# The front of an expert layer: gating, ranking and sorting 4096 tokens, rebuilt in one Trainium2 kernel

## What was changed

All 8 batches of x are loaded at once, into the places of expert weights that come later. In the gate matmuls the gate's weights (32 columns, 24 of them zero) are the stationary side and the turned rows move; the four row tiles of a batch go to four groups of 32 output partitions, and each batch's logits are turned back by one transpose. GpSimd normalizes two of the four tiles of a batch. The choice of experts is made per pair of batches. Ranks come from summed matmuls in bf16 in place of the prefix sums. The sort's one-hot tables are made by a few wide instructions, in bf16, and carry the row number alone; the gate's weight, scale and shift of each token are stored by DMA as 16 bytes behind its row of x in DRAM (rows are now 516 numbers), and come back with the gather. Weights are loaded behind x; those of expert 3 only after the sort, and ScalarE waits for each expert's weights while the first tiles run.

```diff
+DX = D + 4
...
+        gx = [W_all[b % 2][:, E - B // 2 + b // 2] for b in range(B)]
+        free = [W_all[m][:, LENT].rearrange("p k d -> p (k d)") for m in range(2)]
+        turned = [free[s // NB][:, (s % NB) * D:(s % NB + 1) * D] for s in range(2 * NB)]
+        at_row = free[0].bitcast(BF16).rearrange("p (t r) -> p t r", t=NT)
+        at_col = free[1][:, 0:NT * COLS].bitcast(BF16).rearrange("p (t v c) -> p t v c", t=NT, v=2)
...
+        turn_bank = [pT[:, 0], pT[:, 1], py[:, 0], py[:, 1]]
+        gate_bank = [hidden[:, n, 0:P] for n in range(2)]
+        b1_bank = hidden[:, 3, 0:E * KT]
...
+    PAIRS = B // 2
+    EACH = NT // PAIRS
+    HALF = NT // 2
+    CHUNK = 8
+    LEVELS = N // TOK
+    LENT = 3
...
+            for b in range(B):
+                sp.dma_start(gx[b], x_batches[b][:, :, 0:D]).then_inc(loaded[b], 16)
+            def load_weights(e):
+                for m in range(2):
+                    if e >= NB:
+                        sp.wait_ge(g_full, NB * (2 * (e - NB) + m + 1))
+                    sp.dma_start(W_all[m][:, e], (W1, W2)[m][e].rearrange("(k p) d -> p k d", p=P)).then_inc(
+                        loaded[weight_sem[e]], 16)
+            for e in [e for e in range(E) if e != LENT] + [LENT]:
+                if e < NB:
+                    sp.wait_ge(loaded[weight_sem[e]], 16)
+                if e == LENT:
+                    sp.wait_ge(placed, 4)
+                load_weights(e)
...
+                    if t not in ON_ACT:
+                        pool.tensor_scalar(gx[b][:, t], gx[b][:, t], rec_tok[:, NB * b + t, 1:2],
+                                           rec_tok[:, NB * b + t, 2:3], ALU.mult, ALU.add).then_inc(g_norm[1], 1)
...
+            pool.memset(rows[:], 0.0).then_inc(const_step, 1)
+            for b in range(1, B):
+                layernorm(b)
+            for half in range(2):
+                ts = slice(HALF * half, HALF * (half + 1))
+                pool.wait_ge(same_ready, half + 1)
+                pool.tensor_tensor(at_col[:, ts, 1], same_col[:, ts], t_no[:, ts].unsqueeze(2).broadcast_to([P, HALF, COLS]),
+                                   ALU.mult).then_inc(col_ready[1], 1)
+            pool.wait_ge(rec_stored, 16 * PAIRS)
+            pool.wait_ge(ids_ready, 1)
...
+            def take_turned(b, t):
+                act.wait_ge(g_full, NB * b + t + 1)
+                if b >= 2:
+                    act.wait_ge(g_gate, 2 * (b - 2) + 1)
+                act.copy(turned[NB * (b % 2) + t], turn_bank[t]).then_inc(g_copied, 1)
+            def take_gate(b):
+                act.wait_ge(g_gate, 2 * b + 1)
+                if b >= 2:
+                    act.wait_ge(g_gate, 2 * (b - 2) + 2)
+                act.copy(lgT[b % 2], gate_bank[b % 2]).then_inc(lg_copied, 1)
...
+            def store_rec(i):
+                ts = slice(EACH * i, EACH * (i + 1))
+                act.wait_ge(w_ready, i + 1)
+                with nc.allow_non_contiguous_dma("16 bytes beside each row, once"):
+                    act.dma_start(x_in.rearrange("b (t p) d -> p (b t) d", p=P)[:, ts, D:DX], rec_tok[:, ts]).then_inc(rec_stored, 16)
...
+            for b in range(B):
+                take_turned(b, 0)
+                take_turned(b, 1)
+                if b + 1 < B:
+                    normalize_batch(b + 1)
+                if b >= 1:
+                    take_gate(b - 1)
+                take_turned(b, 2)
+                take_turned(b, 3)
+            take_gate(B - 1)
...
+            for half in range(2):
+                ts = slice(HALF * half, HALF * (half + 1))
+                act.wait_ge(same_ready, half + 1)
+                act.activation(at_col[:, ts, 0], same_col[:, ts], ACT.Copy, scale=numbers_p).then_inc(col_ready[0], 1)
+            wait_weights(act, 0)
+            split_high(W_all[0], w1, 0, w1_high)
...
+            def spread_counts(c):
+                dve.wait_ge(placed, c + 1)
+                dve.tensor_copy(spread[:, c], totals[c].broadcast_to([P, P])).then_inc(spread_ready, 1)
...
+            step(dve.memset(level[:, 0:1], -1.0))
+            step(dve.tensor_copy(carry[:].rearrange("p c t e -> p (c t) e"), over_tiles(same, 2 * (NT + 1))))
+            dve.wait_ge(const_loaded, 16 * 3)
+            for b in range(B):
+                row_stats(b)
+                if b in (5, 7):
+                    choose(b // 2 - 2)
+            for i in range(2, PAIRS):
+                choose(i)
+                if i == 2:
+                    spread_counts(0)
+            spread_counts(1)
+            for i in range(PAIRS):
+                weigh(i)
...
+            dve.wait_ge(placed, 3)
+            step(dve.tensor_tensor(over, rank[:, NT].unsqueeze(2).broadcast_to([P, E, LEVELS]),
+                                   level.unsqueeze(1).broadcast_to([P, E, LEVELS]), ALU.is_gt))
+            stepped()
+            step(dve.tensor_reduce(tiles_of, over, AX_X, ALU.add))
+            stepped()
+            step(dve.tensor_tensor(share, before, tiles_of.unsqueeze(1).broadcast_to([P, E, E]), ALU.mult))
+            stepped()
+            step(dve.tensor_reduce(start, share, AX_X, ALU.add))
+            stepped()
+            step(dve.tensor_tensor(pos, rank[:, 0:NT], over_tiles(start, NT), ALU.add))
+            stepped()
+            step(dve.tensor_tensor(pos, pos, hot_of, ALU.mult))
+            stepped()
+            with nc.allow_low_precision("one place below 8192 and seven zeros"):
+                step(dve.tensor_reduce(place_i, pos, AX_X, ALU.add))
+            stepped()
+            dve.tensor_scalar(col_i, place_i, P.bit_length() - 1, None, ALU.arith_shift_right)
+            step(dve.tensor_scalar(row_i, place_i, P - 1, None, ALU.bitwise_and))
+            stepped()
             for half in range(2):
+                ts = slice(HALF * half, HALF * (half + 1))
+                dve.tensor_tensor(same_col[:, ts], col_no.unsqueeze(1).broadcast_to([P, HALF, COLS]),
+                                  col_i[:, ts].unsqueeze(2).broadcast_to([P, HALF, COLS]), ALU.is_equal).then_inc(same_ready, 1)
...
+            for c in range(NT // CHUNK):
+                ts = slice(CHUNK * c, CHUNK * (c + 1))
+                dve.tensor_tensor(at_row[:, ts], row_no.unsqueeze(1).broadcast_to([P, CHUNK, P]),
+                                  row_i[:, ts].unsqueeze(2).broadcast_to([P, CHUNK, P]), ALU.is_equal).then_inc(same_ready, 1)
...
+            dve.wait_ge(placed, 4)
+            step(dve.tensor_scalar(id_f, sorted_[:, 1], float(P), None, ALU.mult))
+            stepped()
+            step(dve.tensor_tensor(id_f, id_f, sorted_[:, 0], ALU.add))
+            stepped()
+            dve.tensor_scalar(ids[:], id_f, float(NO_ROW), None, ALU.add).then_inc(ids_ready, 1)
...
+            def gate(b):
+                pe.wait_ge(g_copied, NB * (b + 1))
+                if b >= 2:
+                    pe.wait_ge(lg_copied, b - 1)
+                for k in range(KT):
+                    for t in range(NB):
+                        op = pe.matmul(gate_bank[b % 2][HD * t:HD * (t + 1)], wg[:, k],
+                                       turned[NB * (b % 2) + t][:, k * P:(k + 1) * P], start=k == 0, stop=k == KT - 1)
+                op.then_inc(g_gate, 1)
...
+                pe.transpose(logits_back(b), lgT[b % 2], ident[:]).then_inc(g_gate, 1)
...
+            for b in range(B):
+                turn(b, 0)
+                turn(b, 1)
+                if b >= 1:
+                    gate(b - 1)
+                turn(b, 2)
+                turn(b, 3)
+                if b >= 1:
+                    turn_back(b - 1)
+            gate(B - 1)
+            turn_back(B - 1)
...
+            for c in range(2):
+                cols = slice(c * P, (c + 1) * P)
+                pe.wait_ge(chosen, PAIRS * (c + 1))
+                pe.matmul(totals[c], hot[:, cols], one, start=True, stop=True).then_inc(placed, 1)
+                if c == 1:
+                    pe.matmul(rank[:, 0:NT], earlier, hot.rearrange("p (t e) -> p t e", e=E), start=False, stop=False)
+                pe.wait_ge(spread_ready, c + 1)
+                op = pe.matmul(rank, spread[:, c], carry[:, c], start=c == 0, stop=c == 1)
+            op.then_inc(placed, 1)
...
+            for t in range(NT):
+                if t % CHUNK == 0:
+                    pe.wait_ge(same_ready, 2 + t // CHUNK + 1)
+                    for n in range(2):
+                        pe.wait_ge(col_ready[n], t // HALF + 1)
+                op = pe.matmul(sorted_.rearrange("p v c -> p (v c)"), at_row[:, t], at_col[:, t].rearrange("p v c -> p (v c)"),
+                               start=t == 0, stop=t == NT - 1)
...
+    x2 = nc.dram_tensor("x_after_cross", (B, S, DX), F32).ap()
```

More of the change, by code:

```diff
@@ L847, in sem, with sems @@
             return ctx.enter_context(nc.semaphore(f"moe_{nm}"))
-        def sems(nm):
-            return [sem(f"{nm}_{i}") for i in range(RING)]
+        def sems(nm, n):
+            return [sem(f"{nm}_{i}") for i in range(n)]
```

(269 more changed lines are left out.)

248 lines of the change are left out of this document (95 added, 153 removed).

## The computation

```python
def _L0_ffn_ref(x, Wg, bg, W1, b1, W2, b2):
    ...
    logits = x_flat @ Wg + bg
    probs = jax.nn.softmax(logits, axis=-1)
    assignments = jnp.argmax(probs, axis=-1)
    h = jnp.einsum('nd,edh->neh', x_flat, W1) + b1[None]
    h = jax.nn.gelu(h, approximate=False)
    eo = jnp.einsum('neh,ehd->ned', h, W2) + b2[None]
    selected = jnp.take_along_axis(eo, assignments[:, None, None], axis=1)[:, 0, :]
    w = jnp.take_along_axis(probs, assignments[:, None], axis=1)
    out = (w * selected).reshape(N, T, d)
    return out
...
x = x + _L0_ffn_ref(_layernorm(x, axis=-1), ...)
```

## The kernel as it stood

| what | value |
|---|---|
| the profiled execution | 2189.86 us |
| its span | 2187.2 us, mean granted clock 0.945 of full |
| TensorE matmul busy | 1982.6 us (91%) |
| VectorE busy | 1400.2 us (64%) |
| ScalarE busy | 1150.3 us (53%) |
| GpSimd busy | 989.6 us (45%) |
| read from and written to HBM | 94.82 and 37.24 MB |

### Profiler output for the unedited kernel

How to read it: one execution, slowest core, us unless ns; L and a number is a source line. 1 busy time by engine, 2 the same in 40 slices (tenths; PEclk the granted TensorE clock), 3 DMA queues, 4 the chain that set the end, 5 groups by cost and what they waited for, 6 DMA issues and landing times. The chain is left out here.

```text
span 2187.2 us, 34853 instructions
## 1 busy us (share of the span) xinstructions
PE 1982.6 (91%) x10933; PEld 1395.2 (64%) x10933; DVE 1400.2 (64%) x2902; ACT 1150.3 (53%) x2171; POOL 989.6 (45%) x1035
## 2 busy tenths in 40 slices
PE   4899999999999838899999999999999587799997
PEld 3667666677666425556565656565655286688896
DVE  4666657666565435767676767676766234688886
ACT  3555555455555422555555555555554243378785
POOL 2356555555564641444444444444444211255544
PEclk9999999999999768999999999999999855899999
DMA  5334353443434243333333334343423256222220
GB/s 154 88 92 130 104 143 104 121 136 94 135 100 104 87 164 83 73 88 102 92 102 93 102 93 102 93 102 93 102 69 88 88 187 230 58 85 80 87 85 24
DMA packets 129135, 227.27 MB, mean 104 GB/s; under 512 B 26362, under 2 KB 27426, under 8 KB 128992
## 3 DMA queue, kind: packets, MB, share of 16 engines
q1 hardware_dynamic: 110640, 194.97, 32.2%
q0 software_dynamic: 12704, 29.44, 4.9%
q10 hardware_dynamic: 5648, 1.07, 0.3%
HBM read 94.82 MB, written 37.24 MB: 60 GB/s over the span
## 5 line engine op out<-in xcount | busy, mean ns | idle before, releaser
L390 POOL TENSOR_TENSOR cross_probs<-cross_probs 128x1024 f32<-128x1024 f32 x128 | 305.2, 2388 | 361.4 <-ACT cross_probs L492 361.3
L590 DVE TENSOR_REDUCE cross_m_col<-cross_sS 128x1 f32<-128x512 f32 x512 | 340.1, 685 | 188.6 <-PE cross_sS L743 185.2
L492 ACT ACTIVATE cross_probs<-cross_sT 128x512 f32<-128x512 f32 x512 | 305.3, 598 | 266.9 <-PE cross_sT L759 261.9
L593 DVE CUSTOM_DVE_ANT_0 self_sS<-self_sS,self_tri 128x128 f32<-128x128 f32 (+3 forms) x512 | 248.9, 504 | 188.9 <-PE self_sS L743 185.7
L492 ACT ACTIVATE self_probs<-self_sT 128x256 f32<-128x256 f32 (+3 forms) x512 | 222.4, 438 | 245.5 <-PE self_sT L759 244.0
L378 POOL TENSOR_SCALAR_AFFINE_SELECT self_probs<-self_probs 128x256 f32<-128x256 f32 x256 | 105.6, 418 | 329.4 <-ACT self_probs L492 329.4
L743 PE MATMUL cross_sS<-cross_stack 97*128 97x512 f32 x512 | 211.1, 421 | 29.4 <-DVE cross_m_col L590 19.4
L759 PE MATMUL cross_sT<-cross_stack 98*128 98x512 f32 x512 | 212.8, 428 | 2.7 <-ACT cross_probs L492 2.7
L390 POOL TENSOR_TENSOR self_probs<-self_probs 128x512 f32<-128x512 f32 (+1 forms) x128 | 210.6, 1664 | 0.3 <-ACT self_probs L492 0.3
L759 PE MATMUL self_sT<-self_stack 98*128 98x256 f32 (+2 forms) x512 | 177.7, 360 | 2.4 <-ACT self_probs L492 2.4
L759 PEld LDWEIGHTS cross_sT<-cross_stack 98*128 98x128 f32 x512 | 94.3, 189 | 127.1 <-ACT cross_probs L492 79.9
(11 more groups left out here) (244 smaller groups left out, 4761.0 us busy)
## 6 DMA issues: line engine op xcount, KB each, us to landing
self_stack<-self_stage SPq DMA_DIRECT2D x384, 128.0 KB, 2.4
cross_stack<-cross_stage SPq DMA_DIRECT2D x288, 128.0 KB
self_rows<-in_x_dram SPq DMA_DIRECT2D x64, 256.0 KB, 3.4
moe_w<-in_L_ffn_W_dram SPq DMA_DIRECT2D x16, 1024.0 KB, 8.9
cross_stack<-cross_stage POOLq DMA_DIRECT2D x96, 128.0 KB, 3.3
x_after_self<-self_rows SPq DMA_DIRECT2D x32, 256.0 KB, 2.4
x_after_self_and_bias<-self_ahead SPq DMA_DIRECT2D x32, 256.0 KB, 2.1
cross_rows<-x_after_self SPq DMA_DIRECT2D x32, 256.0 KB, 4.3
```

The source lines that it names most:

```text
L390: pool.tensor_tensor(total, total, tile_of(n, kb)[:, js, q0:S], ALU.add).then_inc(added, 1)
L492: act.activation(tile_of(n, kb)[:, j, q0:S], sT[:, i % 2, q0:S], ACT.Exp, scale=SCALE).then_inc(exp_done, 1)
L590: dve.tensor_reduce(to, sS[:, k % 2], AX_X, ALU.max).then_inc(s_free, 1)
L593: dve.tensor_tensor_reduce(sS[:, k % 2, 0:width], sS[:, k % 2, 0:width], tri[:, S - P - qb * P:S - P - qb * P + width], 1.0, LOWEST, ALU.a ...
```

## Expected

The prediction took the serial front to bound the kernel, with TensorE at half clock binding its loop. From 2192.9 us, less 33 (loop) and 20 (ranks and sort), plus 6 before the first tile, gave 2146 us, range 2131 to 2161.

## Measured

Run time went down by 3.1%.

The changed kernel takes 2125.49 us, the median of 4 runs from 2121.94 to 2127.11, against 2192.53 us: ratio 0.9692, 95% interval [0.9675, 0.9708]. The profiled execution took 2124.88 us, span 2123.1 us.

What follows compares the result with a forecast made beforehand.

Steps and rivals of the forecast that it cites:

- the front is serial: Everything before the tiles: no tile can start before the sort ends, so time lost there shortens the whole kernel equally.
- the slow gathers of longer rows: Tiles: slow small stores and gathers of 2064-byte rows could make each of 23 tiles wait 2.5 us, giving about 2200 us.
- The loop, forecast to lose 33 us: Loop over batches, 87.7 us before: 7 us per batch at half clock, 36 to 60 us in all, likeliest 55.
- should the clock rise, ScalarE is next: Loop over batches: at a higher TensorE clock, ScalarE would set the length, about 4 us per batch.
- The swap of sides and the four column groups: Gate matmuls: loading 32 columns, not 128, and four overlapping output groups take 2 to 3.5 us per batch at half clock.
- Ranks and sort: From last logits to sorted records: fewer narrow steps and tables take 18 us in place of 37.7, so 20 us less.
- What comes back before the first tile: Sorted records to first tile matmul: 4096 stores of 16 bytes and expert 3's 2 MB of weights add about 6 us.

## Looking back

### Why the prediction was wrong

The main cause of the gain is the loop over the eight batches, which fell from 87.7 to 40.5 us: 47 of some 65 us. It took the new form of the gate matmuls and all of x in place together (putting back either one cost 46 or 28 us); the granted clock rose with them. The shorter ranks and sort gave another 20 us, and 2.6 us were lost again before the first tile.

- **That the front is serial, so what it loses the kernel loses:** right. The first tile matmul started 64.6 us earlier and the span is 64.1 us shorter. The tiles kept their length, so the slow gathers of longer rows that were feared most did not come.
- **The loop, forecast to lose 33 us: this is the step that failed.** It took TensorE to stay at half its full clock, near 7 us a batch, "likeliest 55" us for the loop. The granted clock rose from 0.50 (1.2 GHz) to 1.00 (2.4 GHz) within the second batch and stayed there for the rest of the loop. The gate's 32 instructions took 1.08 us and not 2 to 3.5, TensorE's work for a batch fell just below ScalarE's (3.72 and 4.00 us busy of 4), and a batch took 3.52 us. The loop lost 47.3 us. The prediction had named that case ("should the clock rise, ScalarE is next", about 4 us a batch) but put the lesser weight on it.
- **The range, 2131 to 2161 us:** too narrow for its own terms. With the loop's own lower end of 36 us the sum is 2127 us, outside the range. The measured loop alone puts the sum at 2131.6 us; the smaller loss before the first tile takes it to about 2128. The last 3 us, to 2125.5, lie between the traced executions and the medians, and their cause is open.
- **Why the clock rose:** the form of the gate matmul, as long as x is in place. With the old form put back alone (8 columns move past 128 stationary ones) the kernel took 2171.6 us, 46 more, and the clock went up and down between its levels, for 50 us of it with TensorE busy all the time. With the same matmuls padded by zeros to 96 columns the clock was 1.00 in steady batches and the kernel took 2141.8 us. Padding to 128 columns made even the kernel before faster, 2184.2 against 2191.9 us. By the medians, then, about 30 of the 46 us are the clock and 16 are the smaller work of the new form. But with the new form and only two batches of x in flight the loop's mean clock was 0.67: the form alone did not hold it. The 0.50 of the trace before came with the very instructions that the change replaced, and I had carried it over as if it were a property of the stage.
- **The swap of sides and the four column groups:** right, and at the clock that it assumed nearly right in size. With two batches of x in flight a gate at half clock took 1.93 us, just under the forecast 2 to 3.5; at the full clock it took 1.08 us. The trace before held that figure too: the cross attention's matmuls of this kind, 139.5 us for 1024 instructions with 512 columns, come to an estimate of 1.09 us for 32 instructions with 128, in a stage where nearly all slices of the page read 9 tenths of the full clock or more. The Trainium skill (TensorEngine Tiling (Array Packing), When to Use Tiling) lists this swap for a moving side of 64 columns or fewer, with fourfold column tiling at 32. The traces agree: at the full clock a batch's gate took 1.08 us, against 3.7 to 4.0 in the old form.
- **All of x at once:** needed as well. With two batches in flight and the new gate the kernel took 2153.2 us, 28 more. The two parts are not additive (46 and 28 undone, 47 gained together): each alone leaves the other as the limit.
- **That ScalarE is next:** right. With GpSimd's share of the normalizing given back to it, a batch took 4.91 us and the kernel 2132.3 us.
- **Ranks and sort, from the last logits to the sorted rows, forecast 18 us:** right. They took 17.5 us, against 37.4 before.
- **What comes back before the first tile, forecast 6 us:** 2.6 us. With expert 3's weights loaded after the first gather the way from the sorted rows to the first tile matmul took 11.2 us and not 16.0, so the cause is loads beside the gather (those weights, or the bias rows queued behind them); the small stores and longer rows, which that kernel has too, did not stretch it beyond the 13.4 us of before.

### What to carry to other kernels

In this kernel a granted clock read from a stretch came with the instructions in it and with how steadily they were fed. Before pricing a change of such instructions, price it at both levels, and give the weight to the level that stretches with the new kind of instruction show. When two limits sit close together (TensorE's work and the arrival of x here), undoing one is no measure of its share: with two batches of x in flight the loop still ended 17 us earlier than in the kernel before, with the old gate form 10 us earlier (in the fastest of its four runs), and with both changes 47. Loads that can wait should not be released by the same event that starts the gather on the critical path.

### What the runs showed that was not expected

Giving TensorE more to do made a kernel faster: 120 zero columns in each gate matmul took the kernel before from 2191.9 to 2184.2 us, with the loop's mean clock at 0.83 in place of 0.50. And a TensorE that the profile shows as busy 10.00 of 10 us can fall to half its clock: with the old gate form in the changed kernel a gate took 4.04 us at 1804.53 and 6.83 us at 1811.87, with only transposes and no gap between. That kernel's four runs also spread over 16 us, against 5 us for the changed kernel's, and their mean clock over the whole span falls as the time rises, from 0.949 at 2160.5 us to 0.943 at 2176.7 us.
